# Graph network kernel: VectorE's edge step tied to single gathers, window bases in one packed word

## The diff under test

Each gather now also raises a semaphore of GpSimd's own (`gather_issued`) when the instruction is done. VectorE's step for a batch is put in four parts in another order; in the loop (not in the first three batches and the last) each part begins with a wait until GpSimd has finished gather 0, 1, 2 or 3 of the next batch, and begins with the one-hot `ohC` of that tile. The wait for the count products, which stood before `ohL`, stands before the first `ohC`. `ohS` moves from the start of the step to its end. The first `ohC` semaphore is now raised by `ohH`, the second by the last `ohC`. The three bases of a step, loaded before as three registers, are packed in one 32-bit word by three more VectorE operations ahead of the edges, and are taken apart with register arithmetic. The gathered rows are as before.

```diff
@@ -231,7 +231,7 @@
         m_done, m_read = sem("m_done"), sem("m_read")
         v2, sd2, dmx, sdd = sem("v2"), sem("sd2"), sem("dmx"), sem("sdd")
         y_set, o_done, y_made, bank_read = sem("y_set"), sem("o_done"), sem("y_made"), sem("bank_read")
-        y_step, gathers_begun = sem("y_step"), sem("gathers_begun")
+        y_step, gathers_begun, gather_issued = sem("y_step"), sem("gathers_begun"), sem("gather_issued")
         y2_step, landed_gen = sem("y2_step"), sem("landed_gen")
         landed_y = [sem(f"landed_y{k}") for k in range(3)]
 
@@ -283,6 +283,8 @@
         PQ_AT = FILLS.index(("pq", 0))
         COLS_AT = FILLS.index(("rel", 0))
         PRE = len(FILLS)
+        NEAR, NODE_BITS = 128, 12
+        assert SPAN <= NEAR // 2 and SCOLS <= 1 << NODE_BITS
         HALVES = [(h, n) for h in range(2) for n in range(7)]
         NAT = {"src": srcf, "lo": floF, "hi": fhi, "key": keyF, "rel": relF, "dcol": dclF}
 
@@ -477,7 +479,8 @@
                 g.sem_inc(gathers_begun, 1)
                 for j in range(TILES):
                     G.indirect_dma_start(out=gat[:, q, j, :, :].rearrange("p k f -> p (k f)"), out_offset=None, in_=q_tab,
-                                         in_offset=bass.IndirectOffsetOnAxis(ap=idx[:, q, j:j + 1], axis=0)).then_inc(landed[q], 16)
+                                         in_offset=bass.IndirectOffsetOnAxis(ap=idx[:, q, j:j + 1], axis=0),
+                                         engine_sem=gather_issued).then_inc(landed[q], 16)
 
             def edges():
                 g.wait_ge(s_qtab, 32)
@@ -746,7 +749,8 @@
             link(V.tensor_tensor(tabN[:, :, 3], bmx[:, :], fl[:, :, 1], ALU.max))
             link(V.tensor_copy(tabN[:, :, 7], bmn[:, :]))
             link(V.tensor_copy(tabN[:, :, 4:6], pn))
-            V.tensor_scalar(tabN[:, :, 0:2], pn, float(HI), None, ALU.mult).then_inc(s_keyN, 1)
+            link(V.scalar_tensor_tensor(out=bmx[:, :], in0=pn[:, :, 0], scalar=float(NEAR - 1), in1=pn[:, :, 1], op0=ALU.mult, op1=ALU.add))
+            V.tensor_scalar(tabN[:, :, 0], bmx[:, :], float(NEAR // 2), None, ALU.add).then_inc(s_keyN, 1)
 
             def third_part(i):
                 h, n = HALVES[i]
@@ -763,6 +767,9 @@
                 if i == 7:
                     dve.wait_ge(s_tab, 16)
                     V.tensor_reduce(flags[:, 0:1], tab[:, :].rearrange("o (g c) -> o g c", c=TABC)[:, :, 3], AX.X, ALU.max).then_inc(flag_set, 1)
+            rows = tab[:, :].rearrange("o (g c) -> o g c", c=TABC)
+            link(V.tensor_scalar(rows[:, 1:, 2], rows[:, 0:BATCHES - 1, 7], 7 + NODE_BITS, None, ALU.logical_shift_left))
+            link(V.tensor_tensor(rows[:, 1:, 2], rows[:, 1:, 2], rows[:, 1:, 0], ALU.bitwise_or))
             third_part(13)
 
             for c in range(2):
@@ -815,8 +822,6 @@
 
             def onehots_lo(i, s):
 
-                if later(i, 2):
-                    dve.wait_ge(cp_done[1], i - 1)
                 V.tensor_tensor(ohL[:, s, :, :], iota_l[:, :].unsqueeze(1).to_broadcast([P, TILES, P]),
                                 locol[:, bass.ds(i, 1), :].rearrange("p o j -> p (o j)").unsqueeze(2).to_broadcast([P, TILES, P]),
                                 ALU.is_equal)
@@ -825,30 +830,32 @@
 
                 V.tensor_tensor(ohH[:, s, :, :], iota_l[:, 0:HI].unsqueeze(1).to_broadcast([P, TILES, HI]),
                                 hicol[:, bass.ds(i, 1), :].rearrange("p o j -> p (o j)").unsqueeze(2).to_broadcast([P, TILES, HI]),
-                                ALU.is_equal)
+                                ALU.is_equal).then_inc(ohC_made[0], 1)
 
             def onehots_c(i, s, j):
 
+                if later(i, 2) and j == 0:
+                    dve.wait_ge(cp_done[1], i - 1)
                 kcol = key[:, bass.ds(i, 1), :].rearrange("p o j -> p (o j)")
                 made = V.tensor_scalar(ohC[:, s, j, :], iota_c[:, :], kcol[:, j:j + 1], None, ALU.is_equal)
-                if j % 2:
-                    made.then_inc(ohC_made[j // 2], 1)
+                if j == 3:
+                    made.then_inc(ohC_made[1], 1)
 
             def node(v):
                 return nc.s_assert_within(v, 0, NODES - 1, skip_runtime_bounds_check_because=CLAMPED)
 
-            def load_bases(at, n):
+            def load_word(at):
 
                 return nc.values_load_multi_w_load_instructions(
-                    tab[0:1, bass.ds(at, n)], (mybir.EngineType.DVE,), min_val=0, max_val=(NODES - 1) * HI,
-                    skip_runtime_bounds_check_because=CLAMPED)[1]
+                    tab[0:1, bass.ds(at, 1)], (mybir.EngineType.DVE,), min_val=0, max_val=2 ** 31 - 1,
+                    skip_runtime_bounds_check_because=CLAMPED)[1][0]
 
             def bases_for(i):
 
-                if later(i, 2):
-                    sums, *counts = load_bases(TABC * (i - 1) - 1, 3)
-                    return (node(sums), *counts)
-                return (None, *load_bases(TABC * (i - 1), 2))
+                word = load_word(TABC * (i - 1) + (2 if later(i, 2) else 0))
+                first = node((word >> 7) & ((1 << NODE_BITS) - 1))
+                second = node(first + (word & (NEAR - 1)) - NEAR // 2)
+                return (node(word >> (7 + NODE_BITS)) if later(i, 2) else None, first * HI, second * HI)
 
             def add_count(i, u, base):
                 dve.wait_ge(cst_made[u], i + 1)
@@ -871,49 +878,58 @@
                 dve.wait_ge(s_clears, 32)
                 dve.wait_ge(s_clear2, 1)
 
-            def step(i, s, loads):
-
+            def beside_gather(count):
+
+                if count is not None:
+                    dve.wait_ge(gather_issued, count)
+
+            def step(i, s, loads, first):
 
                 ahead = loads is not None
-                onehots_s(i, s)
+                n = [None] * TILES if first is None else [first + j for j in range(TILES)]
                 if ahead:
+                    beside_gather(n[0])
+                    onehots_c(i + 1, 1 - s, 0)
+                    onehots_lo(i + 1, 1 - s)
+                    beside_gather(n[1])
+                    onehots_c(i + 1, 1 - s, 1)
                     onehots_p(i + 1, 1 - s, loads)
                 if later(i, 1):
                     base = bases_for(i)
+                if ahead:
+                    onehots_hi(i + 1, 1 - s)
                 if later(i, 2):
                     add_sums(i - 2, base[0])
                 if ahead:
-                    onehots_lo(i + 1, 1 - s)
-                    onehots_c(i + 1, 1 - s, 0)
-                    onehots_hi(i + 1, 1 - s)
-                    onehots_c(i + 1, 1 - s, 1)
+                    beside_gather(n[2])
+                    onehots_c(i + 1, 1 - s, 2)
                 if later(i, 1):
                     add_count(i - 1, 0, base[1])
                 if ahead:
-                    onehots_c(i + 1, 1 - s, 2)
+                    beside_gather(n[3])
+                    onehots_c(i + 1, 1 - s, 3)
                 if later(i, 1):
                     add_count(i - 1, 1, base[2])
-                if ahead:
-                    onehots_c(i + 1, 1 - s, 3)
+                onehots_s(i, s)
 
             def edges():
                 onehots_p(0, 0, 16)
+                for j in range(TILES):
+                    onehots_c(0, 0, j)
                 onehots_lo(0, 0)
                 onehots_hi(0, 0)
-                for j in range(TILES):
-                    onehots_c(0, 0, j)
                 cleared()
                 for i in range(3):
-                    step(i, i % 2, 16 * ((i + 1) // 2 + 1))
+                    step(i, i % 2, 16 * ((i + 1) // 2 + 1), None)
                 with dve.Fori(1, BATCHES // 2 - 1) as m:
-                    step(2 * m + 1, 1, 16 * m + 32)
-                    step(2 * m + 2, 0, 16 * m + 32)
-                step(BATCHES - 1, 1, None)
+                    step(2 * m + 1, 1, 16 * m + 32, 8 * m + 9)
+                    step(2 * m + 2, 0, 16 * m + 32, 8 * m + 13)
+                step(BATCHES - 1, 1, None, None)
                 base = bases_for(BATCHES)
                 for u in range(2):
                     add_count(BATCHES - 1, u, base[1 + u])
                 add_sums(BATCHES - 2, base[0])
-                add_sums(BATCHES - 1, node(load_bases(TABC * BATCHES - 1, 1)[0]))
+                add_sums(BATCHES - 1, node(load_word(TABC * BATCHES - 1)))
                 dve.wait_ge(cp_added[1], BATCHES)
                 dve.wait_ge(seg_added, BATCHES)
 
```

## The computation

```python
h = jnp.maximum(_layernorm(x), 0.0)
msg = jnp.concatenate([h[dst], h[src] - h[dst]], axis=-1)      # 64 per edge
t = relu(msg @ W1 + b1); t = relu(t @ W2 + b2); t = relu(t @ W3 + b3)
m = t @ W4 + b4
x = x + segment_sum(m, dst) / max(count(dst), 1)
h = jnp.maximum(_layernorm(x), 0.0)
deg = maximum(segment_sum(ones, src), 1); w = rsqrt(deg[src] * deg[dst])
out = h
for _ in range(10):
    out = 0.9 * segment_sum(w[:, None] * out[dst], src) + 0.1 * h
x = x + out / gamma
```

## Baseline

| | before |
|---|---|
| median of 3 runs | 1406.99 us (1405.17 to 1410.09) |
| the profiled execution's own time | 1404.02 us |
| its span in the trace | 1402.2 us |
| busy: TensorE / VectorE / ScalarE / GpSimd | 1310.0 / 953.4 / 630.6 / 807.3 us |
| chain that ended last, largest shares | GpSimd 36%, TensorE 25%, issue 18%, DMA 11% |
| first and last gather begin | 34.3 and 1046.3 us |

### Its profile

How to read it: one execution, slowest core, us unless ns; L and a number is a source line. 1 busy time by engine, 2 the same in 40 slices (tenths; PEclk the granted TensorE clock), 3 DMA queues, 4 the chain that set the end, 5 groups by cost and what they waited for, 6 DMA issues and landing times.

```text
span 1402.2 us, 45136 instructions
## 1 busy us (share of the span) xinstructions
PE 1310.0 (93%) x15116; PEld 946.6 (68%) x15116; DVE 953.4 (68%) x2694; ACT 630.6 (45%) x1084; POOL 807.3 (58%) x819
## 2 busy tenths in 40 slices
PE   5799999999999999999999999999998899999997
PEld 3466565665556656665555565556557889999997
DVE  8677666666666666666666666666666846667674
ACT  5565555555555555555555555555554810000000
POOL 7577777777777777777777777777760400000000
PEclk8699999999999999999999999999997999999999
DMA  5533333332333333233333333333320000000000
GB/s 123 124 63 62 64 64 62 64 63 62 63 63 63 64 64 63 63 64 63 62 63 63 63 64 62 62 63 64 62 53 13 0 3 3 3 3 3 3 3 14
DMA packets 132435, 71.92 MB, mean 51 GB/s; under 512 B 99760, under 2 KB 118839, under 8 KB 132226
## 3 DMA queue, kind: packets, MB, share of 16 engines
q0 software_dynamic: 25088, 38.59, 13.8%
q1 hardware_dynamic: 106518, 31.84, 10.9%
q10 hardware_dynamic: 764, 0.50, 0.1%
HBM read 64.73 MB, written 4.27 MB: 49 GB/s over the span
## 4 chain that ended last, share of the span: by engine, by line
POOL 36%; PE 25%; issue 18%; DMA 11%; SPq 5%; DVE 3%; ACT 1%; POOLq 0%; DVEq 0%; ACTq 0%
POOL work L479 36%; PE psum L1351 19%; DMA work<-q_tab,idx 6%; SPq L377 4%; DMA idx<-idx_d 4%; PE psum L1205 2%; PE psum L1326 1%; DVE work L986 1%; DMA p_tab<-work 1%; PE psum L1332 1%; DVE C L990 0%; PE psum L1192 0%; SPq L340 0%; ACT C L654 0%; ACT C L556 0%
## 5 line engine op out<-in xcount | busy, mean ns | idle before, releaser
L479 POOL DMA_INDIRECT work<-q_tab,idx x784 | 765.5, 976 | 250.9 <-issue 213.9
L612 ACT ACTIVATE work<-psum 128x500 bf16<-128x500 f32 x392 | 230.2, 587 | 97.2 <-PE psum L1255 76.4
L833 DVE TENSOR_SCALAR work<-iota_c,key 128x500 bf16<-128x500 f16 x784 | 272.8, 348 | 0.1
L1351 PE MATMUL psum<-sT,C 128*128 128x96 bf16 x6250 | 267.7, 207 | 3.2 <-ACT C L654 1.9
L1351 PEld LDWEIGHTS psum<-sT,C 128*128 128x128 bf16 x6250 | 267.3, 98 | 3.6 <-ACT C L654 2.0
L1255 PE MATMUL psum<-work 128*128 128x500 bf16 x784 | 239.7, 373 | 0.0
L812 DVE TENSOR_TENSOR work<-iota_s,relcol 128x256 f32<-128x256 f16 x196 | 83.3, 425 | 205.2 <-PE psum L1246 205.2
L1232 PE MATMUL psum<-work,w2s 64*128 64x512 f32 x392 | 221.9, 646 | 0.0
L1205 PE MATMUL psum<-identb,work 128*64 128x128 bf16 x2352 | 169.6, 222 | 46.2 <-DMA work<-q_tab,idx 41.3
L1246 PEld LDWEIGHTS psum<-work 128*65 128x65 f32 x1568 | 107.7, 138 | 149.2 <-issue 148.6
L1205 PEld LDWEIGHTS psum<-identb,work 128*64 128x64 bf16 x2352 | 139.6, 111 | 94.7 <-DMA work<-q_tab,idx 94.5
(11 more groups left out here) (154 smaller groups left out, 1002.4 us busy)
## 6 DMA issues: line engine op xcount, KB each, us to landing
work<-rel_d SPq DMA_DIRECT2D x196, 96.0 KB
work<-q_tab,idx POOLq DMA_INDIRECT x784
work<-p_tab SPq DMA_DIRECT2D x392, 12.0 KB
idx<-idx_d SPq DMA_DIRECT2D x196, 2.0 KB
sT<-C SPq DMA_DIRECT2D x1, 1000.0 KB, 10.1
C<-C SPq DMA_DIRECT2D x1, 800.0 KB, 12.5
q_tab<-work SPq DMA_DIRECT2D x1, 768.0 KB, 4.7
p_tab<-work SPq DMA_DIRECT2D x1, 768.0 KB, 14.3
```

The source lines that it names most:

```text
L479: G.indirect_dma_start(out=gat[:, q, j, :, :].rearrange("p k f -> p (k f)"), out_offset=None, in_=q_tab, in_offset=bass.IndirectOffsetOnAx ...
L612: A.activation(cst[:, u, :], CP[u][:, 0:PCOLS], ACT.Copy).then_inc(cst_made[u], 1)
L833: made = V.tensor_scalar(ohC[:, s, j, :], iota_c[:, :], kcol[:, j:j + 1], None, ALU.is_equal)
L1351: last = T.matmul(banks[n][:, o:o + 3 * FEAT], C[:, b * PITCH + m * P:b * PITCH + (m + 1) * P], y3[tp][:, b, :, :].rearrange("p k f -> p ( ...
```

## Measured

Change in run time: +1.4%.

| | before | after |
|---|---|---|
| median of 4 runs | 1406.08 us (1402.66 to 1410.09) | 1428.08 us (1421.29 to 1429.96) |
| ratio, 95% interval | | 1.0141 [1.0102, 1.0180] |
| the profiled execution's own time, its span | 1404.02, 1402.2 us | 1429.96, 1428.0 us |
| gathers: mean; end of the last one | 976 ns; 1047.2 us | 1007 ns; 1069.1 us |
| gathers of 0.96 us or less, of 784 | 544 | 169 |

A forecast was written before the change was run, and what follows sets the result against it. The prediction took GpSimd's gathers to bound the edge stage; three quarters of 23.5 us from shorter gathers, about 18 us, with nothing for the packed word, gave 1389 us, range 1380 to 1403 us.

The forecast's parts named there:

- That GpSimd's gathers bound the edge stage, and that VectorE counts only where it lengthens them: Edge stage: 784 gathers busy 765.5 us, idle 250.9 us, fill 34.3 to 1046.3 us; VectorE matters only by lengthening gathers.
- That the lengthening depends on when VectorE's operation falls into the gather: Gathers: 0.94 us if a one-hot begins almost together with the gather, 1.01 us if it begins 0.11 us later.
- That each one-hot, started at a gather's end, falls mostly into GpSimd's idle 0.30 us: Each tile's one-hot waits for a gather's end, so gathers shorten towards the median: at most 784 x (976 - 946) ns = 23.5 us.
- the predicted gain of 18 us: Whole kernel: three quarters of the 23.5 us from shorter gathers, about 18 us, giving 1389 us.
- That `ohT` and the additions behind the one-hots would cost a quarter of the 23.5 us: VectorE's `ohT` and count additions fall into gathers, so only three quarters of 23.5 us, about 18 us, is gained.
- That the packed word is off the path and worth nothing: VectorE: saved register loads lie off the path; three added operations ahead of the edges are taken as nothing.
- The rival, that the signal lengthens the issue gap to give about 1412 us: New semaphore adds 30 ns per gather, 23.5 us comes back, about 1412 us; slower by over 0.3% had chance 0.13.
- That TensorE leaves room for a shorter batch: Edge stage: TensorE waits 94.5 + 41.3 us for gathered rows, leaving room for a batch 0.1 us shorter.
- The size that I gave the aim: Shorter gathers: 23.5 us if every gather took the median, of which about 18 us was expected.

## Afterwards

### Why the prediction was wrong

**The main cause of the 22 us.** Each wait lets a one-hot of 0.35 us begin 0.15 us after a gather's end. The next gather starts 0.30 us after that end, so the one-hot still runs for 0.20 us of it, and the gather takes 1.01 instead of 0.94 us. Before the change 544 of 784 gathers took 0.96 us or less, after it 169; the mean went from 976 to 1007 ns, and the gathers together took 23.6 us more. A kernel that put a spare 64-column operation ahead of each such one-hot, with the same waits, took 1385.06 us; with that operation behind the one-hot it took 1431.19 us. The 46 us between them come from the order of these two operations alone. They are more than 22 us because gathers were also held before the change: against gathers of 0.945 us, the mean is 31 ns longer before and 61 ns after, which times 784 is about 24 and 48 us. The waits are not a loss in themselves: with the waits alone taken out of the changed kernel it took 1453.35 us.

**That GpSimd's gathers bound the edge stage, and that VectorE counts only where it lengthens them: held.** In every kernel measured the time moved with the mean gather: 949 ns at 1385 us (spare operation ahead), 976 at 1406 (before), 1007 at 1428 (after), 1040 at 1453 (after, without the waits). The issue gap stayed 0.30 us.

**That the lengthening depends on when VectorE's operation falls into the gather: held, but I took the wrong operation for the cause.** I compared a one-hot that began 0.01 us into a gather of 0.94 us with one that began 0.11 us into a gather of 1.01 us, and read that an early start inside the gather does the harm. What differed was the operation ahead of it, `ohL`, which lasts 0.69 us. Timeline of the kernel before:

```profile
701.14 0.69 DVE L820 TENSOR_TENSOR work<-iota_l,locol 128x512 bf16<-128x512 f16 x1
...
711.23 0.69 DVE L820 TENSOR_TENSOR work<-iota_l,locol 128x512 bf16<-128x512 f16 x1
```

It ends at 701.83 us, 0.09 us into the gather that starts at 701.74 and takes 0.94; and at 711.92 us, 0.19 us into the one that starts at 711.73 and takes 1.01. The rule that the traces bear out in the main: the VectorE operation that runs just before a gather's start (0.06 to 0.10 us before the recorded one) holds the gather for as long as it lasts beyond 0.12 us into it. With 0.08 us, it gives the length of some 710 of gathers 31 to 760 of the kernel before to within 0.03 us, where a fixed 0.945 us gives 539 of these 730. In the kernel after it gives 679; the misses are nearly all the gathers at which a one-hot began 0.09 to 0.10 us ahead and was itself lengthened, to 0.42 us. It holds for other operations too: with `ohL` put ahead of the one-hot in one part, a gather took 1.36 us. It is not the whole: in the changed kernel without the waits, 60 gathers were held to the end of a second operation that followed close behind the first.

**That each one-hot, started at a gather's end, falls mostly into GpSimd's idle 0.30 us: this step failed, and with it the predicted gain of 18 us.** The one-hot that waits for a gather starts 0.15 us after that gather's end, a delay that the prediction left out, and it takes 0.35 us. So only 0.15 us of it fell into the gap, and it overran the gap by 0.20 us, 0.08 us more than the 0.12 us that cost nothing. One part could be seen beforehand: the one-hot's 0.34 us was in the rows, and is longer than the gap by itself.

**That `ohT` and the additions behind the one-hots would cost a quarter of the 23.5 us that shorter gathers could give: failed.** With the spare operation ahead, they ran inside gathers of 0.94 us. In the kernel after, too, the operation behind the one-hot did not lengthen the gathers that the one-hot held.

**That the packed word is off the path and worth nothing: not borne out.** With the packed word and the new signal alone, in the old order, the kernel took 1420.42 us (1408.87 us before, ratio 1.0118). VectorE's idle time while it loads the bases fell from a median of 0.53 to 0.14 us, so its step meets the gathers' starts at other places; the mean gather rose to 997 ns. What of this is the word's and what the signal's stays open.

**The rival, that the signal lengthens the issue gap to give about 1412 us: not what happened.** The gap stayed 0.30 us, and the slower kernel has another reason. The order, which I did not price at all, is the larger item: word and signal in the old order took 1420.42 us, and with the new order but no waits it was 1453.35 us. That TensorE leaves room for a shorter batch held: in the kernel of 1385.06 us it still waited 84 us in all for gathered rows. The size that I gave the aim was about right: with the spare operation ahead of the one-hot the kernel gains 1.3% (1404.73 to 1385.06 us). But that is another kernel than the one I predicted, and the quarter that I took off for `ohT` and the additions is no part of it, so the agreement is in part luck.

The Trainium skill, in "SBUF — State Buffer", section "Who interferes with whom", says that tensor-against-scalar operations can take a port pair that VectorE shares with GpSimd, that an operation with two SBUF inputs contends with a GpSimd instruction that reads SBUF, and that whoever begins first has it and the other waits. At a gather's start the traces agree: `ohC`, of the first kind, lengthened it to 1.01 us and `ohL`, of the second, to 1.36 us, and an `ohC` that began 0.10 us ahead and did not hold the gather took 0.42 us itself. Its "for the whole instruction" is not what they show for a gather: an `ohC` of 0.35 us that began 0.02 us ahead of the start ran beside a gather of 0.94 us, and neither became longer.

### What to carry to other kernels

When an engine is held by another only at one moment, look for the operation that runs across that moment, not for one that begins near it: list what runs at the start of long and of short instructions, and one rule should fit both. Before a step is tied to an event, add the signal's delay to the length of what it starts, and compare with the gap it is to fit into: here 0.15 + 0.35 us against 0.30 + 0.12. A change off the critical path that shifts phases can cost 1%: a shorter register load, together with one more signal on each gather, did here.

### What the runs showed of the hardware that I had not expected

A GpSimd gather of 0.94 us is sensitive to VectorE at its start: an operation that began 0.11 us or more ahead of it and lasted more than about 0.12 us beyond it held the gather, while those that began 0.03 us ahead or later left it at 0.94 us, but for a few. In between it went either way: `ohL`, 0.69 us long, held all 182 gathers that it led by 0.06 to 0.07 us in the kernel with the 248-column spare operation (1.44 us), and 26 one-hots that led by 0.09 us in the kernel after let the gather through and took 0.41 to 0.42 us themselves. A gather that was held could be held on by the next operation: 60 times in the changed kernel without its waits, with a one-hot that began about 0.2 us into it (1.37 us). VectorE waits too: in the kernel with the old order, the packed word and the signal, the 70 one-hots that began about 0.55 us into a gather took a median of 0.54 us instead of 0.35. From a gather's recorded end to the start of the VectorE operation that waits for its signal it took 0.15 us. In the profiled run after, TensorE's mean granted clock was 0.59 from the last gather to behind the last sum, where it was 1.00 before, and that stretch took 5.1 us longer.
